# Radial stacks issued by ScalarE one a pair, with four stage buffers, in a message-passing kernel

**Profile.** How to read it: one execution, slowest core, us unless ns; L and a number is a source line. 1 busy time by engine, 2 the same in 40 slices (tenths; PEclk the granted TensorE clock), 3 DMA queues, 4 the chain that set the end, 5 groups by cost and what they waited for, 6 DMA issues and landing times.

```text
span 751.1 us, 12785 instructions
## 1 busy us (share of the span) xinstructions
PE 501.7 (67%) x4233; PEld 236.5 (31%) x4233; DVE 519.4 (69%) x1179; ACT 382.6 (51%) x714; POOL 385.8 (51%) x379
## 2 busy tenths in 40 slices
PE   3920274477488388288388288488798348679997
PEld 2410131133233143144144144244344134334443
DVE  4660293699598599599689679789799334255283
ACT  2250074285486378188279189289588155262200
POOL 6207075277377377477477567667775023034400
PEclk9655598699699699699799789799899759689999
DMA  8729568479689779879979978988987440000021
GB/s 263 252 96 225 177 192 221 126 216 253 218 240 243 232 234 240 256 217 229 290 223 223 278 221 229 294 252 225 327 255 231 146 140 2 0 1 0 2 85 53
DMA packets 58484, 142.83 MB, mean 190 GB/s; under 512 B 10560, under 2 KB 30538, under 8 KB 58406
## 3 DMA queue, kind: packets, MB, share of 16 engines
q0 software_dynamic: 25120, 102.91, 46.8%
q1 hardware_dynamic: 24710, 27.50, 13.8%
q10 hardware_dynamic: 8576, 11.48, 4.5%
HBM read 119.15 MB, written 12.39 MB: 175 GB/s over the span
## 4 chain that ended last, share of the span: by engine, by line
DMA 31%; PE 23%; SPq 16%; DVE 15%; issue 7%; ACT 6%; ACTq 1%; POOL 1%; DVEq 1%; POOLq 0%
DMA sum_rows<-stage 24%; PE psum L1318 9%; SPq L343 8%; SPq L397 5%; DVE side L940 3%; DMA radial<-xw 3%; PE psum L1287 2%; DMA xw<-rc_rows 2%; ACT side L623 2%; DVE side L937 2%; ACT side L631 2%; PE psum L1216 1%; DVE work L940 1%; DVE hot L928 1%; DMA bias_parts<-radial 1%
## 5 line engine op out<-in xcount | busy, mean ns | idle before, releaser
L505 POOL DMA_INDIRECT side<-node_table,src_c x234 | 248.5, 1062 | 138.1 <-PE psum L1216 73.5
L1210 PE MATMUL psum<-side,hot 128*32 128x512 f32 x468 | 131.3, 641 | 62.2 <-ACT stage L642 62.1
L623 ACT ACTIVATE side<-key_no,less_key 128x320 bf16<-128x320 f32 x314 | 159.2, 556 | 4.9 <-DVE less_key L903 3.4
L631 ACT ACTIVATE side<-side,one_f 128x640 bf16<-128x640 bf16 x157 | 128.0, 816 | 34.7 <-PE psum L1192 34.7
L1181 PE MATMUL psum<-w2s,radial 123*128 123x384 bf16 x314 | 81.6, 343 | 60.9 <-DVE side L940 28.9
L505 POOL DMA_INDIRECT work<-node_table,src_c x80 | 83.6, 1045 | 73.0 <-PE psum L1216 29.0
L940 DVE TENSOR_TENSOR side<-side,psum 128x768 f32<-128x768 f32 x117 | 110.0, 940 | 0.0
L1216 PE MATMUL psum<-side,hot 128*32 128x128 f32 x1404 | 105.6, 289 | 0.0
L1192 PE MATMUL psum<-side 128*128 128x320 bf16 x314 | 72.4, 313 | 32.3 <-DVE side L924 18.8
L937 DVE TENSOR_TENSOR side<-side,psum 128x512 f32<-128x512 f32 x117 | 78.9, 675 | 12.9 <-DMA side<-node_table,src_c 12.8
L642 ACT COPY stage<-psum 128x128 f32<-128x128 f32 x53 | 13.6, 257 | 130.5 <-DMA sum_rows<-stage 106.7
(11 more groups left out here) (180 smaller groups left out, 705.0 us busy)
## 6 DMA issues: line engine op xcount, KB each, us to landing
radial<-xw SPq DMA_DIRECT2D x54, 180.0 KB
xw<-rc_rows SPq DMA_DIRECT2D x18, 360.0 KB
side<-node_table,src_c POOLq DMA_INDIRECT x234
sum_rows<-stage SPq DMA_DIRECT2D x212, 16.0 KB
node_table<-work ACTq DMA_DIRECT2D x10, 320.0 KB, 2.6
sum_rows<-zeros_bf ACTq DMA_DIRECT2D x1, 2688.0 KB, 21.2
side<-sum_rows ACTq DMA_DIRECT2D x10, 256.0 KB, 4.8
xw<-in_x SPq DMA_DIRECT2D x1, 2304.0 KB
```

The lines of the kernel that those rows point to most:

```text
L505: g.indirect_dma_start(out=rows[i % SLOT_PAIRS][:, j, :], out_offset=None, in_=node_table, in_offset=bass.IndirectOffsetOnAxis(ap=src_c[:, ...
L623: a.activation(key_off[:, b, j, :], key_no[:, :], ACT.Abs, bias=less_key[:, t:t + 1]).then_inc(L["key_off_made"], 1)
L631: a.activation(key_hot[:, b, :, :], key_off[:, b, :, :], ACT.Relu, bias=one_f[:, :], scale=-1.0).then_inc(L["key_hot_made"], 1)
L1210: mm(bank[b][j * SPAN:(j + 1) * SPAN, :], hot[:, i % HOTS, j, 0, :], rows[s][:, j, 0:4 * C], start=first, stop=True, skip_group_check=True)
```

**Old kernel.**

| what | value |
|---|---|
| runs | 744.29, 750.50, 749.17 us; median 749.17 |
| profiled execution | 752.9 us, of it span 751.1 us |
| granted TensorE clock, mean | 0.854 |
| busy in the span | PE 501.7, DVE 519.4, ACT 382.6, POOL 385.8 us |
| HBM traffic | 119.15 MB read, 12.39 MB written |

**Computes.**

```python
x_j = x[src]                                     # gather one row per edge
s_j = silu(s_j @ W1 + b1) @ W3 + b3              # depends on the node only
n   = arange(1, 21);  r = edge_attr2[:, None]
rbf = sqrt(2 / R_CUT) * sin(n * pi * r / R_CUT) / r
cutoff = 0.5 * (cos(pi * r / R_CUT) + 1) * (r < R_CUT)
edge_basis = rbf * cutoff @ W2 + b2              # (E, 384)
split = s_j * edge_basis
s1, s2, s3 = split[:, :128], split[:, 128:256], split[:, 256:]
v_msg = v_j * s1[:, :, None] + s3[:, :, None] * edge_attr1[:, None, :]
x = x + segment_sum(concat([v_msg.reshape(E, 384), s2], 1), dst)
# second half: x_j = x[src]; products with U and V, a gate from Wu1, bu1, Wu2, bu2,
# msg per edge, and again x + segment_sum(msg, dst)
out = layernorm(x0 + x)
```

**Modification.**

- `load_stack` moves from SP to ACT. Piece 0's six DMAs stand behind the last table store; from piece 1 on they stand in the edge loop, two a pair at pairs 10 to 12 for piece 1, and one a pair from `piece_at(i) + 9` on for the others. ACT waits there for `lo_made`, the semaphore of DVE's `low_part`.
- `stage` gets four buffers; `take_total` waits for the store four groups before.
- The ones rows of `radial` and the first bias rows go through GpSimd's queue, early in the table stage. The constants are moved out of piece 0's columns (`r_rad.cut(PG // 2)`).
- The zeros of `sum_rows` are issued by SP after the coefficient's first load, instead of by ACT at 6 us.
- r is stored to `rc_rows` ahead of the edges' loads; SP waits there for r to land.
- Wu1, bu1 and Wu2 are loaded from the loop (after the store of group 45), not before it.
- `load_r` and `load_coef` keep their places after the same stores.

```diff
-        stage = sb("stage", [P, 2, C])
+        stage = sb("stage", [P, STAGES, C])          # STAGES = 4
...
+        r_rad.cut(PG // 2)
         wb = r_rad.cut(C3, rows=N_RBF + 3)
...
             load_rows(r_r, ew, 1, S["ld_r"])
+            sp.wait_ge(S["ld_r"], 32)
+            sp.dma_start(rc_rows[0].rearrange("(g f) -> g f", f=GE), r_r).then_inc(S["r_stored"], 16)
             sp.wait_ge(S["edge_pads"], 5)
             for a, b_, width in ((dst_i, dst, 1), (dst_hi_i, dst, 1), (src_i, src, 1), (ea_r, ea.rearrange("e k -> (e k)"), 3)):
                 load_rows(a, b_, width, S["ld_edges"])
-            sp.wait_ge(S["ld_r"], 32)
-            sp.dma_start(rc_rows[0].rearrange("(g f) -> g f", f=GE), r_r).then_inc(S["r_stored"], 16)
...
-            def load_stack(i):
-                sp.wait_ge(S["lo_made"], i + 1)
-                for q, k in enumerate(STACK):
-                    sp.dma_start(radial[q * N_RBF:(q + 1) * N_RBF, i * PG:(i + 1) * PG].rearrange("p (c f) -> p c f", c=CHUNKS),
-                                 part[:, k, :]).then_inc(stack_in[i], 16)
...
-            sp.wait_ge(S["base_taken"], 1)
-            sp.wait_ge(S["ranges_set"], 1)
-            sp.dma_start(radial[RROWS:RROWS + 3, :].rearrange("p (k f) -> p k f", f=2 * P),
-                         ones_bf[:, :].unsqueeze(1).to_broadcast((3, GW // (2 * P), 2 * P))).then_inc(S["bias_rows_set"], 16)
-            load_stack(0)
+            sp.wait_ge(S["dve_const"], 2)
+            sp.dma_start(sum_rows.rearrange("(p b r) c -> p b (r c)", p=P, b=ZB),
+                         zeros_bf[:, :].bitcast(F32).unsqueeze(1).to_broadcast((P, ZB, 256))).then_inc(S["sums_zeroed"], 16)
             load_r(1)
             load_coef(1)
...
                     if n in pieces:
-                        load_stack(pieces[n])
-                        if pieces[n] + 1 < PIECES:
-                            load_r(pieces[n] + 1)
-                            load_coef(pieces[n] + 1)
+                        load_r(pieces[n])
+                        load_coef(pieces[n])
+                    if pieces and n == NG - 8:
+                        load_weights()
...
-            store_sums({stores_before(i): i for i in range(1, PIECES)})
+            store_sums({stores_before(i - 1): i for i in range(2, PIECES)})
...
+            pool.wait_ge(S["w2_split"], 4)
+            for k in range(3):
+                g.dma_start(bias_parts[k:k + 1, 0:C3], wb_parts[N_RBF + 1:N_RBF + 2, k, :]).then_inc(S["bias_moved"], 16)
...
+            pool.wait_ge(S["dve_const"], 4)
+            g.dma_start(radial[RROWS:RROWS + 3, :].rearrange("p (k f) -> p k f", f=2 * P),
+                        ones_bf[:, :].unsqueeze(1).to_broadcast((3, GW // (2 * P), 2 * P))).then_inc(S["bias_rows_set"], 16)
...
+            def load_stack(i, q):
+                act.wait_ge(S["lo_made"], i + 1)
+                a.dma_start(radial[q * N_RBF:(q + 1) * N_RBF, i * PG:(i + 1) * PG].rearrange("p (c f) -> p c f", c=CHUNKS),
+                            part[:, STACK[q], :]).then_inc(stack_in[i], 16)
...
             store_table(NW - 1)
+            for q in range(PARTS):
+                load_stack(0, q)
...
-                if n >= 2:
-                    act.wait_ge(L["stored"], 64 * (n - 1))
+                if n >= STAGES:
+                    act.wait_ge(L["stored"], 64 * (n - STAGES + 1))
...
+            stack_at = {piece_at(1) + 10 + q // 2: (1, (q, q + 1)) for q in range(0, PARTS, 2)}
+            for i in range(2, PIECES):
+                stack_at.update({piece_at(i) + 9 + q: (i, (q,)) for q in range(PARTS)})
...
+                    if first and i in stack_at:
+                        for q in stack_at[i][1]:
+                            load_stack(stack_at[i][0], q)
```

More of the change, by code:

```diff
@@ L27 @@
 HOTS = 3
+STAGES = 4
 KEY_STEP = 4096
@@ L321, in _ @@
                 load_rows(a, b_, width, S["ld_edges"])
-            sp.wait_ge(S["ld_r"], 32)
-            sp.dma_start(rc_rows[0].rearrange("(g f) -> g f", f=GE), r_r).then_inc(S["r_stored"], 16)
             sp.dma_start(u_uv[:, 0, :], U).then_inc(S["ld_uv"], 16)
             sp.dma_start(v_sb[:, :], V).then_inc(S["ld_uv"], 16)
-            sp.wait_ge(S["w2_split"], 4)
-            for k in range(3):
-                sp.dma_start(bias_parts[k:k + 1, 0:C3], wb_parts[N_RBF + 1:N_RBF + 2, k, :]).then_inc(S["bias_moved"], 16)
             def load_r(i):
@@ L349, in _ @@
             sp.dma_start(rc_rows[1].rearrange("(g f) -> g f", f=GE), coef).then_inc(S["coef_stored"], 16)
+            sp.wait_ge(S["w2_split"], 4)
             for q, k in enumerate(STACK_W):
@@ L396, in store_sums, with load_weights @@
                     for k in range(4):
-                        sp.dma_start(into[:, k, :], stage[k * SPAN:(k + 1) * SPAN, n % 2, :]).then_inc(L["stored"], 16)
+                        sp.dma_start(into[:, k, :], stage[k * SPAN:(k + 1) * SPAN, n % STAGES, :]).then_inc(L["stored"], 16)
                     if n in pieces:
-                        load_stack(pieces[n])
-                        if pieces[n] + 1 < PIECES:
-                            load_r(pieces[n] + 1)
-                            load_coef(pieces[n] + 1)
+                        load_r(pieces[n])
+                        load_coef(pieces[n])
+                    if pieces and n == NG - 8:
+                        load_weights()
                     if pieces and n == NG - 4:
                         load_x()
-            store_sums({stores_before(i): i for i in range(1, PIECES)})
+            def load_weights():
+                sp.dma_start(wu1[:, :, :], Wu1.rearrange("(k p) f -> p k f", p=P)).then_inc(S["ld_weights"], 16)
+                sp.dma_start(bu1c[:, :], bu1.rearrange("(p a) -> p a", a=1)).then_inc(S["ld_weights"], 16)
+                sp.wait_ge(S["filter_made"], NW)
+                sp.dma_start(wu2[:, :], Wu2).then_inc(S["ld_weights"], 16)
+            store_sums({stores_before(i - 1): i for i in range(2, PIECES)})
             with more_passes(sp), sp.Fori(0, EXTRA) as r:
@@ L493, in _ @@
             g.tensor_scalar(stack[:, :], lane_diff[:, :], 0.0, None, ALU.is_equal).then_inc(S["pool_const"], 1)
+            pool.wait_ge(S["pool_const"], 10)
+            pool.wait_ge(S["dve_const"], 4)
+            g.dma_start(radial[RROWS:RROWS + 3, :].rearrange("p (k f) -> p k f", f=2 * P),
+                        ones_bf[:, :].unsqueeze(1).to_broadcast((3, GW // (2 * P), 2 * P))).then_inc(S["bias_rows_set"], 16)
             pool.wait_ge(S["edges_turned"], 5)
@@ L548, in _ @@
             load_x(0, C3, S["ld_v"])
-            act.wait_ge(S["dve_const"], 2)
-            a.dma_start(sum_rows.rearrange("(p b r) c -> p b (r c)", p=P, b=ZB),
-                        zeros_bf[:, :].bitcast(F32).unsqueeze(1).to_broadcast((P, ZB, 256))).then_inc(S["sums_zeroed"], 16)
             act.wait_ge(S["cos_in"], 1)
@@ L611, in _ @@
             store_table(NW - 1)
+            for q in range(PARTS):
+                load_stack(0, q)
+            act.wait_ge(S["w2_moved"], 16 * (PARTS + 6))
+            act.wait_ge(S["bias_moved"], 48)
+            act.wait_ge(S["pool_const"], 10)
             act.wait_ge(S["half_pi_set"], 2)
@@ L639, in take_total @@
                 act.wait_ge(L["combined"], n + 1)
-                if n >= 2:
-                    act.wait_ge(L["stored"], 64 * (n - 1))
-                a.copy(stage[:, n % 2, :], bank[4 + n % 2][:, 0:C]).then_inc(L["sums_taken"], 1)
+                if n >= STAGES:
+                    act.wait_ge(L["stored"], 64 * (n - STAGES + 1))
+                a.copy(stage[:, n % STAGES, :], bank[4 + n % 2][:, 0:C]).then_inc(L["sums_taken"], 1)
             sine_at, high_at, middle_at = piece_pairs(3), piece_pairs(5), piece_pairs(7)
+            stack_at = {piece_at(1) + 10 + q // 2: (1, (q, q + 1)) for q in range(0, PARTS, 2)}
+            for i in range(2, PIECES):
+                stack_at.update({piece_at(i) + 9 + q: (i, (q,)) for q in range(PARTS)})
             def key_pass(first):
```

8 lines of the change are left out of this document (removed).

**Estimate beforehand.** Waits from SP's queue order bound the kernel, then POOL's gathers, DVE and DMA near 50 us a piece. Terms 57 + 44 + 309 + 92 + 165.7 gave 667.7 us of span, 666 us predicted, range 640 to 705.

**Effect.** Change in run time: -9.4%.

The changed kernel takes 678.85 us (median of 10 runs, 676.03 to 681.85), the kernel before in the same session 750.16 us (10 runs). The ratio is 0.9056, 95% interval 0.9024 to 0.9088. The profiled execution has a span of 676.7 us at a mean granted clock of 0.901, where it had 751.1 at 0.854. The forecast was 666 us.

The account below looks back on a forecast made before the run.

Parts of the forecast that it names:

- Table stage and first stack: Start until the first `basis`: table stage 4 us earlier, stack taking 8 us, first `basis` at 57 (bounds 53 to 72).
- POOL's four new issues, ones rows included, lie in its wait of 14.8 us: Table stage: the issues moved to POOL fall in its existing wait, and nothing else needs POOL there.
- The zeros: Zeros of sum_rows, issued near 30: piece 1's loads behind them up to 8 us late, taken as 0.
- First 14 pairs: First `basis` to piece 2's `scaled`: 44 us against 61.9, including 3 us of waiting for r of piece 2.
- Six pieces: `scaled` of piece 2 to that of piece 8: 51.5 us a piece, 309 us against 348.3 (bounds 48.5 and 58 a piece).
- four buffers let ACT run two groups (six pairs, some 16 us) further: Six pieces: one of two reasons given for the stops going, beside SP's queue holding 720 KB ahead of a store, not 1800.
- Last 34 pairs and rest: After piece 8's `scaled`: last pairs 92 us against 87.2, a loss of 5; the rest unchanged at 165.7 us.
- The signs: Changed profile: `basis` near 57, gather near 49, `scaled` near 101 and 410, ACT's store wait under 15, issues near 0.8 us.
- Rows 11: Profile rows of the kernel before, behind a stack: DMA share 1.03 even while the engines do nothing.
- Full engines, 700 us: Rival on the pieces: DMA engines stay full, a piece stays at 58.05 us, only the start is won; chance 0.15.
- ACT's queue blocking: Rival: full queue holds ACT at stack issues, some 880 us at 8.48 us each; 0.03 with other losses taking all.
- POOL the only bound, 650: Rival: POOL never waits for a slot, 314 gathers at 1.40 us from 49, 656 or some 640 us; chance 0.13.

Follow-up runs that it names:

- 11: Changed kernel with ones rows a piece at a time, piece 2's loads early, the counts' clear later, and zeros issued only when stack 0 has landed: 671.24 us.
- 12: Changed kernel with ones rows a piece at a time, piece 2's loads early, the counts' clear later, and zeros issued behind r's first load: 661.80 us.
- 5: Changed kernel with the loads of r and of the coefficient for piece 2 issued ahead of the first group's store: 671.77 us.
- 1: Kernel before with four stage buffers and nothing else: 728.34 us, ratio 0.9759.
- 2: Kernel before with two stage buffers and its own start, stacks issued from ACT from piece 1 on: 702.87 us, ratio 0.9338.
- 3: Changed kernel with two stage buffers instead of four: 680.88 us, ratio 0.9115.
- experiment 4: Changed kernel with stack DMAs from piece 3 on carrying one sixth of their bytes, same number of issues: 680.04 us, ratio 0.9101.
- 7: Changed kernel with POOL's clear of the counts put behind DVE's first steps on r: 679.16 us, ratio 0.9080.
- 8: Changed kernel with the zeros of sum_rows issued behind r's first load, at 13.90 instead of 37.66: 679.37 us, ratio 0.9084.
- 9: Changed kernel with the ones rows sent a piece at a time, piece 0's by GpSimd's queue, the others on SP: 677.16 us, ratio 0.8983.

**Why the prediction came out as it did.**

The time was 12.9 us over the forecast of 666, inside the range of 640 to 705. That it came so near is in part luck: 20.5 us late at the start met 11.5 us early behind it. In span, the miss is 9.0 us (676.7 against 667.7); the other 3.9 come from the profiled run before lying 3.7 us above its median, which the changed kernel's did not.

*Table stage and first stack: missed by 8.7 us.* The 4 us of earlier start came (17.49 for 21.30), and stack 0 landed 8.27 us after its last issue, where 8 was taken. But its first DMA went out, behind the last table store, at 53.05, where about 44 was taken. The step that failed is "POOL's four new issues, ones rows included, lie in its wait of 14.8 us". It priced the issue of the ones rows on POOL and not what their bytes do to the DMA engines: 243 KB on under three engines for 14 us, with the table stores and `w2s` held up beside them. The price stood in the trace of the kernel before: there SP issued the same rows at 48.06, and PE waited for them until 64.67, 16.6 us later.

```profile
64.67 1.01 PE L1230 MATMUL psum<-zeros_bf 128*128 128x512 bf16 x2 [13.65 <-DMA radial<-ones_bf]
```

Through the late coefficient store that also pushed POOL's clear onto DVE's first step on r (5.05 us). The zeros were taken at 0 with the table stores' landing left out; they are a part of it, as 11 and 12 show. With all three gone (12) the first gather is at 49.21, the 49 of the forecast; the first `basis` is at 61.20, still 4 us over it. Of these, 2.4 are stack 0's, which then needs 10.39 us, among the gathers.

The Trainium skill (DMA: Bandwidth & Descriptors, section "Why a DMA increments its semaphore by 16 and not by 1") says that a transfer is dealt to the largest number of engines, up to 16, that divides the sizes of the slowest dimensions of both its access patterns. For three rows that is three engines; the trace agrees, with 2.7 engines' worth of q0 from 22 to 28 us, and the run with wide rows lands hardly sooner.

*First 14 pairs: missed by 11.9 us.* The step that failed is "I add 3 us of waiting". The load of r for piece 2 is issued at 96.02 behind the group's store and then needs 14.11 us, 13.59 of them with DVE standing. 16.20 us stood for this very load in the earlier trace rows, and the forecast put nearly all of it down to the six stacks ahead in the queue. They are no longer ahead, but they are still beside it: piece 1's stack goes out on ACT in the 6 us up to the load, and with the gathers it keeps the engines full (DMA share 1.02 from 96 to 110, 62.4% gathers, 24.0% ACT's queue). That this sharing makes the 14 us is read from the shares. With the load out of the way (5) the stretch takes 44.3 us, the 44 of the forecast.

*Six pieces: 301.4 us against 309.* The stop for the stores went with the stacks out of SP's queue, as forecast (1 against 2), though the runs do not part the queue from the spreading. One of the two causes given did not hold: "four buffers let ACT run two groups (six pairs, some 16 us) further" earns nothing once the stacks are gone from SP's queue (3). The floor of 50.5 us from POOL's gathers was met within 0.3, and the 1 us on top of it was not needed.

*Last 34 pairs and rest* came within 2.6 and 1.3 us.

*The signs.* ACT's wait for a store is gone and its issues stayed near 0.79 us. The first gather, the first `basis` and both `scaled` came 8 to 21 us late. DVE's wait for gathered rows was to grow "from a few us to tens"; it was 12.8 us already and became 19.0:

```profile
DVE side L937 <- DMA side<-node_table,src_c: 12.8, 15, 1.9
```

Rows 11 were read as full DMA engines "while the engines do nothing"; from 364 to 368 DVE is busy for 3.17 of the 4 us and POOL for 2.83. No term of the sum changes by it.

*The rivals.* Full engines, 700 us: the engines are fuller (0.92 for 0.83), but experiment 4 shows that their rate does not set the pace, and experiment 2 that a piece gets short once the stacks leave SP's queue. ACT's queue blocking: 0.93 us at most. POOL the only bound, 650: the pieces lie there, the start does not; with the gathers from 49.21 on, as this rival has them, kernel 12 takes 661.80, 6 us over its 656.

**What to carry to other kernels.**

A transfer is priced twice: at its issue, and by the engines it holds while it lands. The 243 KB for three destination rows took 16.6 us from SP and 14.6 from GpSimd, and the transfers beside them were slow too; cut such a transfer into parts that go out with what needs them. Where a store or a load decides, look at what stands ahead of it in its queue before adding buffers, and at what other queues have in flight beside it. And where three causes lie one behind the other, undoing each alone shows nothing: read in each trace what came late next, then undo them together.

**What the runs showed of the hardware.**

DVE's step on r (120x768, float32) took 0.60 to 0.62 us with POOL idle or issuing, and 5.05 us with POOL's clear of 5.44 us started 0.79 us before it; it ended 0.40 us after the clear. The same pair gave 1.72 us before the change, when the step started 4.14 us into a clear of 5.44; it ended 0.42 us after that clear. The Trainium skill (SBUF — State Buffer, section "SBUF: two separate sides") says that DVE in a mode that uses both ports and POOL take turns at a shared port pair, whichever starts first holding it for its whole instruction; the three kernels in which the two do not meet (7, 8, 9) agree.

Of the gathers most take 0.95 us, as those before DVE's loop starts; with DVE at work single ones take up to 2.47, and the mean is 1.09. Over 314 gathers that is, as an estimate, some 44 us of POOL's pace. Whether DVE causes it, and by the same port, was not tried.
